# Token stage of a conv and attention block: earlier first projection, six routing rounds, places ahead of the choice

### What does this kernel compute?

```python
x = x + conv_attn(groupnorm(x))            # 1x1 qkv, attention, 3x3 depthwise, then the projection
t = tokens(x)
# window attention: key = t_n @ K, logits = key @ t_n.T, relu, window of 24, softmax, times t_n
t = t + window_attention(layernorm(t))
# mixture of 8 experts, one expert per token
h = layernorm(t)
probs = softmax(h @ gate_w + gate_b)
idx = argmax(probs)
pos = cumsum(one_hot(idx))[idx] - 1        # place of the token in its expert, in token order
kept = pos < C                             # C = 1440 rows for each expert
buf[idx, pos] = h                          # scatter
y = relu(buf @ w1 + b1) @ w2 + b2
t = t + y[idx, pos] * prob * kept
```

### What does the change do?

TensorE and VectorE wait at the start for three constants (`wp`, `bp`, `ident`) instead of all eleven loads; the other eight are waited for at the top of step 1. The sync engine issues `bp` and `ident` behind chunk 0's loads. The last two rounds, of 4 and 2 chunks, become three, of 3, 2 and 1. `place_tokens` moves from behind `normalise` to ahead of `less_best`, so in its step it also comes ahead of the mask of the softmax and of the moments.

```diff
-        ROUNDS = ((0, 6), (6, 12), (12, 18), (18, 22), (22, 24))
+        ROUNDS = ((0, 6), (6, 12), (12, 18), (18, 21), (21, 23), (23, 24))
...
+        proj_in = sem("f_proj_in")
...
         def _(sp):
-            for dst, src in ((wp[:], w_proj.rearrange("(k p) n -> p k n", p=P)), (bp[:], bp_cols[:]), (ident[:], eye[:])):
-                sp.dma_start(dst, src).then_inc(consts_in, 16)
+            sp.dma_start(wp[:], w_proj.rearrange("(k p) n -> p k n", p=P)).then_inc(proj_in, 16)
...
             load_chunk(0)
+            sp.dma_start(bp[:], bp_cols[:]).then_inc(proj_in, 16)
+            sp.dma_start(ident[:], eye[:]).then_inc(proj_in, 16)
...
-            dve.wait_ge(consts_in, 11 * 16)
-            ts(near[:], near[:], temp[:], None, ALU.mult).then_inc(masks_done, 1)
-            dve.wait_ge(masks_done, 1)
-            dve.wait_ge(pool_set, 9)
+            dve.wait_ge(proj_in, 3 * 16)
             for s in range(STEPS):
+                if s == 1:
+                    dve.wait_ge(consts_in, 8 * 16)
+                    ts(near[:], near[:], temp[:], None, ALU.mult).then_inc(masks_done, 1)
+                    dve.wait_ge(masks_done, 1)
+                    dve.wait_ge(pool_set, 9)
...
                 if real(s):
                     add_residual(s)
+                for r in round_after(s - GATE_LAG - 2):
+                    place_tokens(r)
                 for r in round_after(s - GATE_LAG - 1):
                     less_best(r)
...
                 if real(s):
                     normalise(s)
-                for r in round_after(s - GATE_LAG - 2):
-                    place_tokens(r)
...
         def _(act):
-            act.wait_ge(consts_in, 11 * 16)
             act.wait_ge(pool_set, 9)
...
             for s in range(STEPS):
+                if s == 1:
+                    act.wait_ge(consts_in, 8 * 16)
...
         def _(pe):
-            pe.wait_ge(consts_in, 11 * 16)
-            pe.wait_ge(pool_set, 9)
+            pe.wait_ge(proj_in, 3 * 16)
...
             for s in range(STEPS):
+                if s == 1:
+                    pe.wait_ge(consts_in, 8 * 16)
+                    pe.wait_ge(pool_set, 9)
```

### What did one profiled run look like?

The page is one execution under the profiler, slowest core; times in us unless marked ns, Lnnn a source line. Parts: engine busy times, 40 slices in busy tenths (PEclk is TensorE's granted clock), DMA queues, the critical chain, the costliest instruction groups (busy, mean ns, idle before and its releaser), DMA issues. The chain is left out here.

```text
span 2916.6 us, 48199 instructions
## 1 busy us (share of the span) xinstructions
PE 2682.9 (92%) x17369; PEld 1688.6 (58%) x17369; DVE 2276.3 (78%) x3100; ACT 1674.0 (57%) x1880; POOL 517.0 (18%) x342
## 2 busy tenths in 40 slices
PE   6887999999999999999999995899994999999995
PEld 6775444444444444444444442576663888888893
DVE  6553899998999989999999996576764777777764
ACT  4555888878888878888888883344440222222222
POOL 2332011111111101111111111013224111111120
PEclk9998999999999999999999998999995999999995
DMA  6986231422413315233142112654422222222217
GB/s 241 297 288 220 54 88 42 108 57 65 95 45 74 83 28 108 56 75 88 42 108 56 42 40 85 203 175 141 119 73 83 82 73 70 72 73 74 71 38 264
DMA packets 185437, 298.74 MB, mean 102 GB/s; under 512 B 21080, under 2 KB 156448, under 8 KB 181088
## 3 DMA queue, kind: packets, MB, share of 16 engines
q1 hardware_dynamic: 170591, 264.48, 33.0%
q0 software_dynamic: 8064, 21.54, 2.4%
q10 hardware_dynamic: 6528, 9.44, 0.9%
HBM read 166.95 MB, written 119.02 MB: 98 GB/s over the span
## 5 line engine op out<-in xcount | busy, mean ns | idle before, releaser
L751 ACT ACTIVATE aprobs<-ass 128x1440 f32<-128x1440 f32 (+1 forms) x960 | 1217.5, 1321 | 300.1 <-PE ass L811 296.6
L682 DVE TENSOR_TENSOR asums<-asums,aprobs 128x1920 f32<-128x1920 f32 (+1 forms) x400 | 875.8, 2244 | 57.4 <-ACT aprobs L751 57.3
L2380 ACT ACTIVATE erelu<-eph,eb 128x480 f32<-128x480 f32 x192 | 127.3, 663 | 482.4 <-PE eph L2473 475.7
L626 POOL TENSOR_TENSOR ao<-ao,arden 128x480 f32<-128x480 f32 (+1 forms) x40 | 107.9, 2698 | 1303.4 <-DVE arden L688 1303.4
L825 PE MATMUL aso<-aprobs,v_first 128*32 128x480 f32 (+1 forms) x2880 | 329.0, 559 | 0.0
L825 PE MATMUL aso<-aprobs,av 128*32 128x480 f32 (+1 forms) x2880 | 328.1, 558 | 0.0
L2486 PE MATMUL epy<-ew,ehid 128*120 128x256 f32 x2304 | 288.5, 286 | 29.4 <-DVE ey L2434 29.2
L2486 PEld LDWEIGHTS epy<-ew,ehid 128*120 128x120 f32 x2304 | 281.1, 187 | 32.5 <-DVE ey L2434 32.0
L2473 PE MATMUL eph<-ext,ew 128*128 128x480 f32 x1152 | 257.0, 382 | 7.3 <-issue 6.2
L2473 PEld LDWEIGHTS eph<-ext,ew 128*128 128x128 f32 x1152 | 215.8, 189 | 41.8 <-issue 6.5
L811 PE MATMUL ass<-q_first,k_first 128*128 128x480 f32 (+1 forms) x864 | 221.2, 388 | 20.0 <-issue 17.0
(11 more groups left out here) (203 smaller groups left out, 3106.3 us busy)
## 6 DMA issues: line engine op xcount, KB each, us to landing
ewhole<-w SPq DMA_DIRECT2D x16, 1024.0 KB, 6.3
slots<-fzeros SPq DMA_DIRECT2D x30, 396.0 KB, 5.2
ex<-slots SPq DMA_DIRECT2D x24, 495.0 KB, 4.7
cx<-x SPq DMA_DIRECT2D x12, 768.0 KB, 7.2
qh<-chi SPq DMA_DIRECT2D x24, 384.0 KB, 3.2
kh<-chi SPq DMA_DIRECT2D x24, 384.0 KB, 3.9
ql<-clo SPq DMA_DIRECT2D x24, 384.0 KB, 4.3
kl<-clo SPq DMA_DIRECT2D x24, 384.0 KB, 4.7
```

Of the source, the lines that this page charges most:

```text
L626: nc.gpsimd.tensor_tensor(o_sb[:, i, 0:w], o_sb[:, i, 0:w], rden[:, 0:w], ALU.mult).then_inc(scaled, 1)
L682: nc.vector.tensor_tensor(total, first, probs[:, slot:slot + HG, 0:w], ALU.add).then_inc(add_done, 1)
L751: nc.scalar.activation(probs[:, slot:slot + end - t, 0:w], ps_s[:, t % BANKS:t % BANKS + end - t, 0:w], ACT.Exp, scale=SCALE).then_inc(exp ...
L2380: nc.scalar.activation(relu[:, f % 2], ps_h[f % 4][:, 0:RW], ACT.Relu, bias=b1_sb[:, e, f:f + 1]).then_inc(relu_done, 1)
```

### How fast was the old version?

| what | before |
|---|---|
| time, median of 3 runs (lowest to highest) | 2925.09 us (2924.51 to 2931.44) |
| time of the profiled execution | 2918.53 us |
| its span | 2916.6 us |
| busy share of the span: PE, DVE, ACT, POOL | 92%, 78%, 57%, 18% |
| first issue of the token stage's DMAs | 1797.04 us |
| first matmul of the token stage | 1812.23 us |
| last scatter issued to `slots` | 2240.30 us |
| first load from `slots` by the experts | 2244.7 us |

### What was expected?

It saw TensorE idle or slow at the token stage's ends, with GpSimd's scatters the limit at the last end. Gains of 8 + 4 + 1.5, near 13 us, gave 2912 us, between 2904 and 2920.

### What happened to the run time?

The kernel needs nearly the same time, 0.33% less.

The changed kernel takes 2916.28 us (median of 11 runs, 2910.07 to 2923.71) and the kernel before 2925.09 us (11 runs, 2921.32 to 2931.44). The ratio of the means is 0.9967, with a 95% interval of 0.9955 to 0.9979: about 9 us faster. The profiled execution has a span of 2908.3 us, against 2916.6.

A forecast was written before the change was run, and what follows sets the result against it.

The forecast's parts named there:

- The start: Token stage's start: first matmul waits for `ident`, not the last gate bias, so the whole pipeline moves 8 us earlier.
- The end: Stage's end: with a three-chunk round, places are ready before the last `rstd2`, so GpSimd's last scatter starts 4 us earlier.
- The middle: Full rounds: place ahead of mask delays norm 3.4 us, frees output 1.2; about 1 us gained in two rounds, 1.5 summed.
- The strongest way to the other side: Three places delay the whole loop 4.5 us each, 13.5 in all; start gain shrinks to 3 us; time about 2932 us.

### Why the prediction held, and which of its terms was wrong

The forecast was 2912 us, between 2904 and 2920, faster by over 0.3% with a chance of 0.70. Measured were 2916.28 us, 0.33% faster, with an interval of 0.21% to 0.45% that reaches to both sides of that bound. The direction and the range held; the sum of 13 us was too large by 4, because one of its three terms had the wrong sign. That the time still fell into the range was partly luck: the new start gave more than forecast and the range left 8 us for the rest.

In what follows a full round is one of the three rounds of six chunks, and placing it means that VectorE works out its rows of `slots`; the step that does it is called a place step. How far a trace is ahead is read at one point of the token stage, counted from the stage's first memset, against the trace of the kernel before.

**The start, 8 us forecast.** The step was that the first projection, freed from the gate bias, begins when the identity matrix lands. The first matmul came 8.9 us earlier in its stage, and 6.7 us of that were left after four chunks. With the new start alone the kernel took 2914.41 us against 2925.78, and its last scatter came 8.4 us earlier. Mechanism and size were right.

**The end, 4 us forecast.** The step was that a round of three chunks has its places ready before the last scale of the second norm, so that GpSimd no longer waits 5.5 us for them. It does not; between that scale and the last scatter the changed kernel gains 5.2 us. With the shorter last rounds alone (and their places ahead of the next choice), the trace gains 5.2 us there too, and the kernel took 2922.02 us against 2925.78. By the traces the term was a little small: I had the last round's places limit the end, and they were ready in time.

**The middle, 1.5 us gained by forecast.** This step failed. I had seen that the place of a full round, 4.5 us of VectorE moved ahead of the mask, delays the norm by 3.4 us, and I took TensorE's wait for it as harmless since the outputs come out earlier. I had not asked what the wait does to TensorE's clock. In the changed kernel TensorE stands idle for 1.8 to 2.2 us ahead of the norm transposes of a place step, and then runs for some 10 us at 1.2 GHz: in the 12 us from the wait on, the granted clock is 0.57 to 0.59, and in the first place step the transposes take 1.54 us (0.87 before) and the next projection 4.68 us (4.34 before, where 3.4 us of the step ran at half clock; 2.75 at full clock). The three full rounds cost 3.3, 2.1 and 4.1 us. Of the 11.9 us that the start and the end gave in the traced run, 9.5 went there; the trace still shows 5.7 us gained because the traced run of the kernel before had lost 3.3 us of its own to a stretch at half clock.

**The main cause of the measured outcome** is therefore a gain at the two ends of the stage, part of it eaten in the middle by moving the places. By time, the new start alone brings 11 us and the shorter last rounds alone 4. With the move alone, the kernel took 2936.93 us against 2925.78, 11 us lost. With everything but the move (the full rounds placed behind the norm as before) it took 2910.24 us, so in the changed kernel the move costs about 6 us. 11 and 4 less 6 are the 9 us measured; with the 11 of the move alone it would be 4, and the spread of the runs does not let the parts add up more closely than that.

**That it is the clock** was shown by filling the wait: with three useless matmuls, 2.20 us of work, ahead of the transposes of each place step, the clock stayed at 2.4 GHz behind the first two places (1.00 over 12 us; in the third it fell for 3.4 us), the norm came as late as without them, and the kernel took 2901.71 us. Across the first two full rounds it gained 1.3 and 2.5 us on the kernel before, where the changed kernel lost 3.3 and 2.1. Part of that gain is a weakness of the trace of before, which ran 3.4 us at half clock in each of these rounds; against a kernel with the places behind the norm and a full clock there, the move gains 0.5 and 0.9 us, so at full clock it brings about what the forecast had counted for it. With six such matmuls, 4.14 us of work, the clock stayed up behind the places too, but the transposes came 2 us late, the clock fell in three other steps, and the time was 2916.47 us.

**A wait of 2 us alone does not bring the clock down.** With the places behind the norm TensorE idles 1.8 us as well, further on in the step, ahead of the projection; in the second full round of the kernel before, and in the first two of the changed kernel with the full rounds placed as before, the clock stayed at 1.00 over the 12 us around that wait. It fell in all six place steps of the two kernels that wait right behind the output products. Why this place of the wait matters was not tested.

The Trainium skill describes such losses in "TensorE: Matmul & The Clock Gate", section "HAM oscillation — how this bites in real kernels": waits between bursts of matmuls put TensorE's clock back to the half rate, and the remedy is to arrange the work so that TensorE stays busy. The remedy agrees with the traces, with 0.57 in the 12 us behind the open wait and 1.00 behind the filled one. The waits described there are longer than the 1.8 to 2.2 us here, at which that section would not expect a fall; the clock fell all the same, and the measurement decides.

**The strongest way to the other side**, as I had put it, was that the places delay the whole loop by their full 4.5 us in each of three rounds. That was nearer to what happened than the forecast's own term: the loss was 9.5 us in place of 13.5, but the start's gain did not shrink to 3 us.

### What carries over to other kernels?

When work is moved ahead on an engine with slack, ask which engine it makes wait, and where: here a wait of 2 us, shifted from ahead of the projection to ahead of the norm transposes, cost 4.6 us in each of two rounds through the clock behind it. Where a short wait of TensorE can't be avoided, try filling it with matmuls that nobody reads, and measure how long they take: three of them won 15 us, six won nothing. And time each part of a change alone: here the new start alone was worth as much as all three parts together.

### What did the runs show of the hardware that I had not expected?

The granted clock also falls in steps where TensorE does not wait. In the kernel before, in step 20, the transposes follow the outputs without a gap and still run at half clock (TensorE's timeline):

```profile
2121.70 0.69 PE L1564 MATMUL fps<-fvw,ftail_t 24*128 24x256 f32 x2
...
2122.33 1.39 PE L1574 MATMUL fps<-fident,fxn 128*128 128x128 f32 x6
...
2124.15 2.57 PE L1591 MATMUL fpsg<-fgw,fxt 128*128 128x8 f32 x12
```

The same is seen with the move of the places alone in step 8, with the full rounds placed as before in step 9, and with the new start alone in step 12; each cost 3.3 to 5.0 us, and in these four traces the fall came right behind the output products, whose second half has only 24 rows. The step is another one in each run. This is probably part of why the runs of one kernel spread over 8 to 22 us: with the shorter last rounds alone, the fastest run (2908.74 us) had a mean granted clock of 0.958 and the slowest (2929.16 us) 0.951. It is also why two traces alone can't be compared to the microsecond. What decides in which step it comes was not tested.
